# A two-layer expert with its first layer computed in turned form and its weights loaded for each tile

### What is the reference?

```python
x = x + _L0_gnn_ref(_layernorm(x), ...)
x = x + _L0_ffn_ref(_layernorm(x)[None], ...)[0]
x = x + _L1_gnn_ref(_layernorm(x), ...)
x = x + _L1_ffn_ref(_layernorm(x)[None], ...)[0]

def _L0_ffn_ref(x, gamma, beta, Wr, br, W1, b1, W2, b2):   # E=8, D=256, H=512
    ...
    for e in range(E):
        h = gelu(einsum('bsd,dh->bsh', xn, W1[e]) + b1[e])
        y_e = einsum('bsh,hd->bsd', h, W2[e]) + b2[e]
        y = y + y_e * w_full[..., e, None]
```

### What does the change do?

The weights of the first layer become the stationary operand and the turned nodes the moving one, so that the hidden tile arises with the hidden index on the partitions, as the second layer wants it. The bias, now one value for each partition and block, comes from the turned parameters (`b1_T`) and is broadcast along the rows. The turn of the hidden rows (TensorE) and its copy (VectorE) are gone. As the place of a stationary operand is fixed, the weights of a tile's expert are loaded for each tile from HBM into one of three buffers by SyncE, which reads the expert's number into a register.

```diff
-                sp.dma_start(W10_sb[:, e], W10[e].rearrange("(k p) h -> p k h", p=P)).then_inc(w0_in, 16)
                 sp.dma_start(W20_sb[:, e], W20[e].rearrange("(k p) h -> p k h", p=P)).then_inc(w0_in, 16)
...
+            def load_first(i):
+                if i >= XW:
+                    sp.wait_ge(l1_mm, i - XW + 1)
+                sp.load([x_reg], expert_row[0:1, i:i + 1])
+                e = sp.snap(x_reg, min_val=0, max_val=NX - 1)
+                sp.dma_start(w1x[i % XW].rearrange("p (e k h) -> p e k h", e=1, k=KD), W10_p[:, ds(e, 1), :, :]
+                             ).then_inc(w1x_in[i % XW], 16)
+
+            sp.wait_ge(experts_ok, 1)
+            for i in range(TE + XW + 1):
+                if i < TE:
+                    load_first(i)
+                if i > XW:
+                    store_outputs(i - XW - 1, (i - XW - 1) % 2)
...
             def first_layer(i, b, e):
                 pe.wait_ge(xT_ok, i + 1)
+                pe.wait_ge(w1x_in[i % XW], 16 * (i // XW + 1))
                 wait_from(pe, hb_ok, i - 1)
-                for k in range(KD):
-                    mm = pe.matmul(bank[b][:, 0:H0], xT[b][:, k * P:(k + 1) * P],
-                                   W10_f[:, ds(e * (KD * H0) + k * H0, H0)], start=(k == 0), stop=(k == KD - 1))
+                for c in range(HC):
+                    for k in range(KD):
+                        mm = pe.matmul(bank[b][:, c * P:(c + 1) * P],
+                                       w1x[i % XW][:, k * H0 + c * P:k * H0 + (c + 1) * P],
+                                       xT[b][:, k * P:(k + 1) * P], start=(k == 0), stop=(k == KD - 1))
                 mm.then_inc(l1_mm, 1)
...
-            def turn_hidden(i, b):
-                pe.wait_ge(h_ok, i + 1)
-                wait_from(pe, hT_ok, i - 1)
-                for k in range(HC):
-                    tr = pe.transpose(bank[2 + b][:, k * P:(k + 1) * P], hp[b][:, k * P:(k + 1) * P], ident[:, :])
-                tr.then_inc(h_tr, 1)
...
             def second_layer(i, b, e):
-                pe.wait_ge(hT_ok, i + 1)
+                pe.wait_ge(h_ok, i + 1)
                 wait_from(pe, ye_ok, i - 1)
                 for k in range(HC):
-                    mm = pe.matmul(bank[4 + b][:, 0:D], hT[b][:, k * P:(k + 1) * P],
+                    mm = pe.matmul(bank[4 + b][:, 0:D], hp[b][:, k * P:(k + 1) * P],
                                    W20_f[:, ds(e * (HC * D) + k * D, D)], start=(k == 0), stop=(k == HC - 1))
                 mm.then_inc(l2_mm, 1)
...
             def hidden_bias(i, b, e):
                 dve.wait_ge(l1_mm, i + 1)
-                wait_from(dve, h_tr, i - 1)
-                dve.tensor_tensor(hp[b], bank[b][:, 0:H0], b1_b[:, ds(e * H0, H0)], ALU.add).then_inc(hb_ok, 1)
-
-            def turned_hidden(i, b):
-                dve.wait_ge(h_tr, i + 1)
                 wait_from(dve, l2_mm, i - 1)
-                dve.tensor_copy(hT[b], bank[2 + b][:, 0:H0]).then_inc(hT_ok, 1)
+                dve.tensor_tensor(hp[b].rearrange("p (c s) -> p c s", s=P),
+                                  bank[b][:, 0:H0].rearrange("p (c s) -> p c s", s=P),
+                                  b1_T[:, ds(e * HC, HC)].unsqueeze(2).to_broadcast([P, HC, P]), ALU.add
+                                  ).then_inc(hb_ok, 1)
```

More of the change, by code:

```diff
@@ L186, in program @@
         par = sb("par", [P, 192])
+        b1_T = par[:, P + 32:P + 64]
         bn_s = sb("bn_s", [P, 2, 2 * NX])
@@ L239, in program @@
         par_a = wk(8480, P)
-        par_b = work[0:32, 8608:8608 + P]
+        par_b = work[0:64, 8608:8608 + P]
         SP0 = 3 * NX * KD * D
@@ L284, in program @@
         inv_soh = [wk(8192 + a * P, P) for a in range(4)]
-        b1_b = wk(0, NX * H0)
         xt = [wk(4096 + b * D, D) for b in range(XR)]
@@ L288, in program @@
         hp = [wk(7424 + b * H0, H0) for b in range(2)]
-        hT = [wk(8448 + b * H0, H0) for b in range(2)]
         ys = [wk(9472 + b * D, D) for b in range(2)]
@@ L300, in program @@
         count_b3 = count_b.rearrange("p (b c) -> p b c", c=EC)
-        W10_f = arena[:, 0:NX * KD * H0]
+        XW = 3
+        w1x = [arena[:, q * KD * H0:(q + 1) * KD * H0] for q in range(XW)]
         W20_f = arena[:, NX * KD * H0:NX * KD * H0 + NX * HC * D]
-        W10_sb = W10_f.rearrange("p (e k h) -> p e k h", e=NX, k=KD)
         W20_sb = W20_f.rearrange("p (e k h) -> p e k h", e=NX, k=HC)
@@ L319, in program @@
         w0_in = sem("w0_in")
+        w1x_in = [sem(f"w1x_in{q}") for q in range(XW)]
         w1_in = sem("w1_in")
-        par_T = sem("par_T")
-        par_ok = sem("par_ok")
+        par_step = sem("par_step")
         bn_sq = sem("bn_sq")
@@ L371, in program @@
         h_ok = sem("h_ok")
-        h_tr = sem("h_tr")
-        hT_ok = sem("hT_ok")
         l2_mm = sem("l2_mm")
@@ L430, in program @@
         stores = [16 * -(-(NT - b) // 2) for b in range(2)]
-        NPAR = 8 + 2 + 4 + 2 + 2 + 1
+        NPAR = 8 + 1 + 2 + 4 + 2 + 2 + 1
         rounds4 = T // (BUF * UG)
@@ L459, in _ @@
                 sp.dma_start(par_a[16 * k:16 * k + 16, :], a.rearrange("e (c p) -> (e c) p", p=P)).then_inc(par_in, 16)
+            sp.dma_start(par_b[32:64, :], b10.rearrange("e (c p) -> (e c) p", p=P)).then_inc(par_in, 16)
             for k, a in enumerate((m2, v2)):
@@ L509, in _ @@
             sp.wait_ge(xn_out, 16 * NG)
-            sp.wait_ge(xn_tr, NG)
-            sp.dma_start(b1_b, b10.rearrange("e h -> (e h)").unsqueeze(0).to_broadcast([P, NX * H0])).then_inc(bias_in, 16)
             def store_outputs(i, b):
@@ L515, in store_outputs @@
                 sp.dma_start(routed_y[ds(i * P, P), :], ys[b]).then_inc(ys_out[b], 16)
-            with sp.Fori(0, ER) as j:
-                for b in range(2):
-                    store_outputs(j * 2 + b, b)
+            W10_p = W10.rearrange("e (k p) h -> p e k h", p=P)
+            x_reg = sp.alloc_register("sp_e")
+            def load_first(i):
[11 more added lines that the diff above has]
+                    store_outputs(i - XW - 1, (i - XW - 1) % 2)
             sp.wait_ge(l2_mm, TE)
@@ L711, in _ @@
             pe.transpose(bank[0][:, 0:P], par_a[:, :], ident[:, :])
-            pe.transpose(bank[0][:, P:P + 32], par_b[:, :], ident[0:32, 0:32])
+            pe.transpose(bank[0][:, P:P + 64], par_b[:, :], ident[0:64, 0:64])
             nrow = 4 * D + 2 * NX
@@ L716, in _ @@
                 mm = pe.matmul(bank[1 + k][:, 0:b - a], ones[0:1, :], row_a[0:1, a:b], start=True, stop=True)
-            mm.then_inc(par_T, 1)
+            mm.then_inc(par_step, 1)
             pe.wait_ge(masks_step, 1)
@@ L774, in _ @@
                 pe.wait_ge(t_out[b], RB)
-            pe.wait_ge(par_ok, 1)
+            pe.wait_ge(par_step, 2)
             def relations(i, b):
@@ L881, in first_layer, with second_layer @@
                 pe.wait_ge(xT_ok, i + 1)
+                pe.wait_ge(w1x_in[i % XW], 16 * (i // XW + 1))
                 wait_from(pe, hb_ok, i - 1)
-                for k in range(KD):
-                    mm = pe.matmul(bank[b][:, 0:H0], xT[b][:, k * P:(k + 1) * P],
-                                   W10_f[:, ds(e * (KD * H0) + k * H0, H0)], start=(k == 0), stop=(k == KD - 1))
+                for c in range(HC):
[3 more added lines that the diff above has]
+                                       xT[b][:, k * P:(k + 1) * P], start=(k == 0), stop=(k == KD - 1))
                 mm.then_inc(l1_mm, 1)
-            def turn_hidden(i, b):
+            def second_layer(i, b, e):
                 pe.wait_ge(h_ok, i + 1)
-                wait_from(pe, hT_ok, i - 1)
-                for k in range(HC):
-                    tr = pe.transpose(bank[2 + b][:, k * P:(k + 1) * P], hp[b][:, k * P:(k + 1) * P], ident[:, :])
-                tr.then_inc(h_tr, 1)
-            def second_layer(i, b, e):
-                pe.wait_ge(hT_ok, i + 1)
                 wait_from(pe, ye_ok, i - 1)
                 for k in range(HC):
-                    mm = pe.matmul(bank[4 + b][:, 0:D], hT[b][:, k * P:(k + 1) * P],
+                    mm = pe.matmul(bank[4 + b][:, 0:D], hp[b][:, k * P:(k + 1) * P],
                                    W20_f[:, ds(e * (HC * D) + k * D, D)], start=(k == 0), stop=(k == HC - 1))
@@ L909, in expert_round @@
                         turn_nodes(i + 2, b)
-                    turn_hidden(i, b)
                     if b == 0 or not last:
@@ L917, in _ @@
             pe.matmul(bank[5][:, 0:T], ones[0:1, :], bucket_f0, start=True, stop=True).then_inc(brow_step, 1)
-            pe.wait_ge(w0_in, 16 * 2 * NX)
+            pe.wait_ge(w0_in, 16 * NX)
             for b in range(2):
@@ L1134, in _ @@
             act.wait_ge(const_set, NCONST)
-            act.wait_ge(par_T, 1)
-            act.activation(par[:, 0:P + 32], bank[0][:, 0:P + 32], ACT.Copy)
+            act.wait_ge(par_step, 1)
+            act.activation(par[:, 0:P + 64], bank[0][:, 0:P + 64], ACT.Copy)
             nrow = 4 * D + 2 * NX
@@ L1140, in _ @@
```

(7 more changed lines are left out.)

### What does the profiler show before the change?

The page is one execution under the profiler, slowest core; times in us unless marked ns, Lnnn a source line. Parts: engine busy times, 40 slices in busy tenths (PEclk is TensorE's granted clock), DMA queues, the critical chain, the costliest instruction groups (busy, mean ns, idle before and its releaser), DMA issues.

```text
span 2894.5 us, 48787 instructions
## 1 busy us (share of the span) xinstructions
PE 2283.8 (79%) x12917; PEld 1567.3 (54%) x12918; DVE 1804.2 (62%) x4162; ACT 1373.6 (47%) x2816; POOL 1384.7 (48%) x1525
## 2 busy tenths in 40 slices
PE   0299977776776378897578885888888699999998
PEld 0144434333443265565456664666666477777776
DVE  3978987888888775444469996666666631212211
ACT  0186656666666211221466663555555343333333
POOL 1377747777777102222588885777777400000000
PEclk9999989999999659998755556888888799999999
DMA  2071014533333311123521112333333300000000
GB/s 66 29 286 49 1 52 148 173 100 98 98 98 101 49 63 48 55 62 109 158 54 46 47 40 59 107 106 107 107 106 106 68 0 10 0 9 9 0 9 8
DMA packets 109825, 205.77 MB, mean 71 GB/s; under 512 B 29354, under 2 KB 73920, under 8 KB 106304
## 3 DMA queue, kind: packets, MB, share of 16 engines
q0 software_dynamic: 51776, 124.35, 16.0%
q1 hardware_dynamic: 57984, 80.69, 8.3%
HBM read 160.58 MB, written 44.37 MB: 71 GB/s over the span
## 4 chain that ended last, share of the span: by engine, by line
PE 35%; POOL 22%; DVE 20%; issue 14%; DVEq 4%; DMA 2%; ACT 1%; SPq 1%; ACTq 0%; POOLq 0%
POOL arena L607 12%; PE banks L946 12%; PE banks L974 6%; DVE work L1613 5%; POOL arena L656 5%; DVE X L1734 4%; PE banks L899 4%; PE banks L884 3%; PE banks L781 3%; DVE work L1721 2%; PE banks L797 2%; POOL arena L666 2%; DVE work L1612 1%; POOL work L607 1%; POOL work L649 1%
## 5 line engine op out<-in xcount | busy, mean ns | idle before, releaser
L607 POOL DMA_INDIRECT work<-relation_table,idx x416 | 397.4, 955 | 175.8 <-issue 121.5
L797 PE MATMUL banks<-work 128*128 128x416 f16 x1704 | 354.9, 353 | 147.2 <-DVE work L1613 143.1
L607 POOL DMA_INDIRECT arena<-gat_table,idx x416 | 394.3, 948 | 148.9 <-issue 125.7
L1231 ACT ACTIVATE work<-iota_tile,early 128x416 f16<-128x416 f16 x386 | 243.8, 632 | 233.3 <-PE banks L797 231.1
L1317 ACT ACTIVATE arena<-banks,bn_t,bn_s 128x320 f32<-128x320 f32 x320 | 196.3, 616 | 312.3 <-PE banks L946 312.1
L797 PEld LDWEIGHTS banks<-work 128*128 128x128 f16 x1704 | 133.9, 99 | 361.1 <-DVE work L1613 206.4
L1095 PE MATMUL banks<-arena 128*128 128x260 f32 x832 | 297.3, 499 | 25.8 <-DVE work L2159 18.7
L1613 DVE SCALAR_TENSOR_TENSOR work<-banks,early 128x256 f16<-128x256 f32 (+1 forms) x576 | 314.8, 600 | 0.7 <-PE banks L797 0.6
L2035 DVE SCALAR_TENSOR_TENSOR X<-banks,wf,X 128x256 f32 (+1 forms) x200 | 88.9, 480 | 350.0 <-PE banks L974 350.0
L619 POOL DMA_INDIRECT sorted_edges<-early x208 | 209.5, 1007 | 165.6 <-DVE early L1583 101.1
L2080 DVE TENSOR_REDUCE work<-banks 128x1024 f32 (+1 forms) x208 | 247.3, 1215 | 12.9 <-PE banks L1055 11.4
(11 more groups left out here) (326 smaller groups left out, 3938.7 us busy)
## 6 DMA issues: line engine op xcount, KB each, us to landing
relation_table<-work SPq DMA_DIRECT2D x25, 1024.0 KB, 4.0
work<-column_rows SPq DMA_DIRECT2D x104, 128.0 KB, 2.9
arena<-in_L_ffn_W_dram SPq DMA_DIRECT2D x16, 512.0 KB
routed_outputs<-work SPq DMA_DIRECT2D x58, 128.0 KB, 1.7
work<-relation_table,idx POOLq DMA_INDIRECT x416, 2.8
arena<-gat_table,idx POOLq DMA_INDIRECT x416, 2.8
arena<-in_L_ffn_W_dram SPq DMA_DIRECT2D x16, 256.0 KB, 7.0
sorted_edges<-early POOLq DMA_INDIRECT x208
```

The costliest lines, as they stand in the source:

```text
L607: pool.indirect_dma_start(dest[c][u], None, table, bass.IndirectOffsetOnAxis(ap=idx[:, at:at + 1], axis=0)).then_inc(arrived[c], 16)
L797: mm = pe.matmul(bank[at + f][:, 0:T], slot_oh[u][:, f * P:(f + 1) * P], tile_oh[u], start=(first and u == 0), stop=(last and u == 3))
L1231: step.done(act.activation(away[u - 1], iota_tile[:, :], ACT.Abs, scale=-1.0, bias=tiles[:, ds(j * 4 + u, 1)]))
```

### How long did it take before?

| | |
|---|---|
| time, median of 3 runs | 2900.46 us (2897.69 to 2902.14) |
| profiled execution: its time, its span | 2896.57 us, 2894.5 us |
| first to last start of the first layer's matmuls (L884) | 1083.3 to 1351.8 us |
| first to last start of the bias of the first layer (L1939) | 1091.9 to 1352.6 us |
| 1100 to 1357 us: TensorE busy, VectorE busy, ScalarE busy | 240.08, 121.34, 57.26 us of 257 |
| 1100 to 1357 us: granted TensorE clock, DMA share, GB/s | 0.99, 0.20, 56 |

### Faster or slower?

New time over old: 0.9848, so faster.

The kernel with the change takes 2856.45 us (median of 4 runs, 2854.67 to 2857.73), the kernel before 2901.11 us beside it (4 runs, 2897.69 to 2902.14): 44.7 us less, a ratio of 0.9848 with a 95% interval of 0.9831 to 0.9865. Its profiled execution took 2857.31 us with a span of 2855.4 us. In the new program the first layer is L894, the second L903, the turn of the nodes L885, the first bias L1942 and the load of the weights L519.

The account below looks back on a forecast made before the run. TensorE was taken to set the pace of the expert stage. Turns (25.5 us), wait (about 15) and stage's ends (some 3) together save 44 us, giving 2857 us, range 2846 to 2878.

Parts of the forecast that it names:

- 58 x 0.44 = 25.5 us of turns: Expert stage, TensorE: the four turns of the hidden rows, 0.44 us a tile, go in 58 tiles, saving 25.5 us.
- About 15 us of wait behind the copy: Expert stage, before the second layer: TensorE's wait for VectorE's copy of the turned hidden rows goes, saving about 15 us.
- The first layer costs "no more than now": Expert stage, first layer: sixteen passes of 128 columns at 0.11 us each take 1.76 us, no more than now.
- the rival in which they do not: First layer: weight loads of 192 ns do not hide, 3.07 us a first layer, about 2930 us; slower in all 0.09.
- Some 3 us at the stage's ends: Ends of the expert stage: the second tile's first layer no longer stands behind the first GELU, saving an estimated 3 us.
- Together 44 us: Whole kernel: the sum of the savings from the turns, the wait and the stage's ends, 44 us.
- The new load fits its 9.3 us: Expert stage: each tile's 512 KB weight load has about 9.3 us to land and should fit.
- the strongest way to the other side: Weight loads: 512 KB land in 14 us, 5.25 us a tile, about 2950 us; slower in all 0.09.
- The bias broadcast costs what it did: Expert stage, VectorE: broadcasting the first layer's bias costs the same as before.

### Why was the prediction right, and where its terms were off?

It forecast 2857 us (2846 to 2878), and the kernel with the change takes 2856.45 us against 2901.11 before. The cause it named is the cause: TensorE sets the pace of the expert stage, and the change takes from it the four turns of the hidden rows and the wait for VectorE's copy of them. With turn and copy alone left out (the second layer then reads the hidden rows unturned), and the first layer and its resident weights as they were, the kernel took 2849.1 us against 2899.2, 50.0 us less. With the turns kept and only the copy and its wait left out it took 17.2 us less. That the total came within 1 us is luck, though: it came of terms that were off and made each other good.

- *58 x 0.44 = 25.5 us of turns.* Right: a turn held TensorE for 0.43 to 0.44 us from its start to that of the first layer, and it is gone.
- *About 15 us of wait behind the copy.* This term was mis-sized: it is about 23 us. The 15 us are what the idle column showed, eight waits of 14.5 us in all. That column starts counting at the modelled end of the matmuls before, which lies some 0.16 us behind the earliest start of the next group, so 18 waits of 0.25 us hardly appear in it. By the distance from the start of the first layer to that of the second, 116.8 us in the 56 tiles behind the first less 56 x 1.72, the wait was 20.5 us: one of 5.8, seven of 1.4 to 1.5, the rest small. The last tile had another 1.0 us. Starting again cost some 0.1 us each, 2.5 us (1.83 us in place of 1.73 for a second layer), and behind the longest wait TensorE ran at half clock (granted 0.50) and lost another 2.5 us. Of these 26.5 us one wait of 3.2 us stays, where VectorE's edge features hold up the bias.
- *The first layer costs "no more than now".* A size that was off: 1.79 us against 1.72, in 56 tiles 3.7 us. The prediction took the pace from the turns, 0.11 us for a change of weights and 128 columns, 1.76 us for a first layer, and put the difference at nothing, though its own 1.72 us of work is less; the passes start every 0.1117 us. Weight loads of 192 ns each did hide, and the rival in which they do not, 3.07 us for a first layer, did not happen. The new layout itself costs these 3.7 us: without turn and copy a tile is 3.67 us with 512 moving columns and, in the kernel with the change, 3.73 with 128. The Trainium skill ("TensorE: Matmul & The Clock Gate", "Wait — 56ns, not 53.3ns?") puts about 2.5 ns on each matmul at the full clock beside its columns. The trace agrees from 512 to 256 columns, 0.430 against twice 0.216 us, 2 ns, and shows more at 128: twice 0.1117 is 7.5 ns over 0.216.
- *Some 3 us at the stage's ends.* It was 4.1 us: from the first bias to the first second layer 5.6 us before and 1.5 after, since the first layer of the second tile is done while TensorE waits for the first GELU. Of it 1.5 us is the clock: before, that first layer ran at about half clock, 3.27 us in place of 1.72.
- *Together 44 us.* In the expert stage 25 + 23 + 4 - 4 is 48 us by these terms, and 48.1 us were measured there in the two profiled executions (265.4 against 217.3 us); the medians are 44.7 us apart. What parts the two is not settled. The stage itself varies: with the same tile it took 220.4 us when all but the first three tiles' loads were left out, and 220.1 us when the eight early loads that the change drops were put back into the edge stage, 45 us less than before, as TensorE fell to about half clock behind the wait that stays. The entry of the stage varies too, 7.4 us later with the change in this pair. Between the six kernels profiled the sums over the edges that come before it ended anywhere from 969 to 977 us, so scatter has most of that; whether the missing early loads have up to 3 us of it is open.
- *The new load fits its 9.3 us.* Right, and the strongest way to the other side, loads that land in 14 us, did not come: they landed in 3.6 us (6.4 the longest), and with only three loads in all the kernel took 2855.05 us with the same tile. The 7.0 us on which that rival rested belong to 24 loads issued within 16 us, of which the shortest took 2.7 us to land and the longest 10.4; that they wait for one another fits this, and was not tested by itself. The Trainium skill ("DMA: Bandwidth & Descriptors", "Anatomy of one DMA — SWDGE (gpsimd) path") has, for transfers that GpSimd issues, a fit of 2.0 us and the bytes at 436 GB/s, by which 512 KB are an estimated 3.2 us. The shortest of the loads here, which SyncE issues, agrees with 3.2 us; the median is 3.6.
- *The bias broadcast costs what it did.* Right: 692 ns against 691.

### What carries over to other kernels?

Where an intermediate is turned only to be the stationary operand of the next matmul, compute it turned from the start: the work of the turn, the copy out of PSUM and the wait for the engine that copies all go, here 50 us for a price of about 4 in the first layer. Price a wait by the distances between starts, not by the idle column, and add what the clock does behind the longest one. Do not price a transfer by the landing time of a burst: here 256 KB in a burst landed in 7.0 us and 512 KB issued by itself in 3.6 (medians). With three buffers such loads, 206 GB/s of traffic in all, cost nothing that shows.

### What did the runs show of the hardware?

The same stop of TensorE can cost its clock or not. A wait of 3.0 to 3.1 us behind VectorE's edge features stands in four of the kernels. With the change, the second layer that follows runs at full clock (granted 1.00; 1175.07 to 1176.89, 1.82 us):

```profile
1175.07 1.99 PE L903 MATMUL banks<-arena,work 128*128 x8 [3.04 <-ACT work L1288]
1176.89 0.38 PE L885 MATMUL banks<-ident,work 128*128 128x128 f32 x2
```

With only the first three tiles' weights loaded it takes 3.22 us, at a granted clock of 0.53:

```profile
1171.48 3.38 PE L903 MATMUL banks<-arena,work 128*128 x8 [3.04 <-ACT work L1288]
1174.70 0.38 PE L885 MATMUL banks<-ident,work 128*128 128x128 f32 x2
```

With the early loads put back it takes 3.57 us (granted 0.50), and in the kernel before without turn and copy 2.90 (0.62). The first second layer of the stage took 1.83 us with the change (granted 1.00) and 3.32 with three loads (0.54). Together the two make nearly all of the difference between a stage of 217.3 us and one of 220.4 us at the same tile of 3.73 us: 3 us between two profiles can be the clock alone.
